# Unread bf16 products around the first layer's experts, and one row transpose moved behind the first scores

### What is the reference?

```python
x = x + L0_xattn(layernorm(x), ctx, ...)    # 3 rounds of slot attention with a GRU
x = x + L0_ffn(layernorm(x), ...)           # 8 experts, the best 2 for each row
x = x + L1_xattn(layernorm(x), ctx, ctx, mask, W_Q, W_K, W_V, W_O)   # 16 heads of 8
x = x + L1_ffn(layernorm(x), ...)           # 8 experts, the best 2 for each row

# L0_ffn, the core
hmid = relu(einsum('ceh,ehi->cei', inputs_tokens, experts_inter))
out = einsum('cei,eih->ceh', hmid, experts_out) * inputs_weights[:, :, None]
combined = zeros((T, h)).at[used_tokens].add(out.reshape(-1, h))

# L1_xattn, the core
scores = einsum('bhqd,bhkd->bhqk', q, k) / sqrt(DK)
weights = softmax(where(mask == 0, -inf, scores))
attn = einsum('bhqk,bhkd->bhqd', weights, v)
```

### What was edited?

A helper `occupy` issues a number of bf16 products, the identity against 480 columns of a constant tile, into PSUM bank 2; nothing reads what they leave there. It is called with 44 of them before the first layer's experts and with 44 behind them. The body that ended `step` becomes `transposes`; for batch 0 of the loop it is called behind the first half of the scores, and no longer at the end of `step(-1)`.

```diff
@@ -1265,8 +1265,16 @@
                 for s in range(SLOTS):
                     expert(l, E // SLOTS - 1, s, last_one=(s == SLOTS - 1))
 
+            def occupy(o, count):
+
+                for _ in range(count):
+                    pe.matmul(o[:, 0:HG * M], ident_bf[:, :], adds[:, :, :].rearrange("p j m -> p (j m)"), start=True, stop=True)
+
+            pe.wait_ge(setup_done, 2)
             pe.wait_ge(F["tot"], len(CALLS))
+            occupy(bank[2], 44)
             experts_pe(0)
+            occupy(bank[2], 44)
 
             def scores(b, half, first):
 
@@ -1322,6 +1330,8 @@
 
             def step(n):
                 round_of(n, 0)
+                if n == 0:
+                    transposes(0)
                 b = n - 1
                 if inside(b):
                     pe.wait_ge(C["nm"], b + 1)
@@ -1362,7 +1372,12 @@
                     if inside(n + 1):
                         pe.matmul(bank[4][:, QU], wT[:, W_QQ, :], x[:, HA], start=True, stop=True).then_inc(C["qv"], 1)
                 round_of(n, 1)
-                m = n + 1
+                if n != -1:
+                    transposes(n + 1)
+
+            def transposes(m):
+
+                n = m - 1
                 if -1 <= m <= B + 4:
                     if m > -1:
 
```

### Where does the old version spend its time?

The page is one execution under the profiler, slowest core; times in us unless marked ns, Lnnn a source line. Parts: engine busy times, 40 slices in busy tenths (PEclk is TensorE's granted clock), DMA queues, the critical chain, the costliest instruction groups (busy, mean ns, idle before and its releaser), DMA issues.

```text
span 797.4 us, 15777 instructions
## 1 busy us (share of the span) xinstructions
PE 696.3 (87%) x5556; PEld 508.2 (64%) x5556; DVE 502.9 (63%) x1529; ACT 402.4 (50%) x1105; POOL 409.1 (51%) x566
## 2 busy tenths in 40 slices
PE   5899998899888766399975999999999994799997
PEld 3666566556555454288861677777767773678887
DVE  4666779888888883022214678888888867723322
ACT  4778766656665413223340566666666651322232
POOL 6512123311186456810006678888877544699920
PEclk9999999999999957799995899999999997689999
DMA  8200500000011000224421011100000000224534
GB/s 192 59 13 25 198 1 1 0 2 1 2 39 41 23 20 10 56 64 119 132 72 41 23 28 32 27 23 17 13 12 13 6 2 1 79 60 119 142 100 109
DMA packets 58474, 38.21 MB, mean 48 GB/s; under 512 B 9194, under 2 KB 53924, under 8 KB 58404
## 3 DMA queue, kind: packets, MB, share of 16 engines
q1 hardware_dynamic: 52996, 31.60, 14.7%
q0 software_dynamic: 4096, 5.28, 2.4%
q10 hardware_dynamic: 1312, 0.43, 0.3%
HBM read 26.25 MB, written 14.16 MB: 51 GB/s over the span
## 4 chain that ended last, share of the span: by engine, by line
PE 63%; DVE 18%; ACT 9%; issue 4%; POOL 3%; DMA 2%; ACTq 0%; POOLq 0%; DVEq 0%
PE ps L1234 9%; PE ps L1243 9%; PE ps L1306 5%; PE ps L1290 4%; PE ps L1310 4%; PE ps L1281 3%; PE ps L1388 3%; ACT hT L730 3%; PE ps L1061 2%; PE ps L1098 2%; PE ps L1046 2%; PE ps L1442 2%; DVE mxa L1861 2%; POOL rows L505 1%; PE ps L1081 1%
## 5 line engine op out<-in xcount | busy, mean ns | idle before, releaser
L594 POOL DMA_INDIRECT yg<-res,slot_i x64 | 68.8, 1075 | 91.7 <-DMA res<-ye 75.3
L1861 DVE TENSOR_REDUCE mxa<-ps 128x8 f32<-128x960 f32 x64 | 74.1, 1157 | 39.2 <-PE ps L1290 38.9
L901 ACT ACTIVATE pT<-ps 120x1024 f32<-120x1024 f32 x64 | 65.5, 1024 | 59.8 <-PE ps L1310 59.8
L1243 PEld LDWEIGHTS ps<-w,hT 128*128 128x128 f32 x640 | 76.5, 192 | 5.1
L505 POOL DMA_INDIRECT rows<-hs,slot_i x64 | 65.7, 1026 | 22.2 <-issue 17.8
L1243 PE MATMUL ps<-w,hT 128*128 128x128 f32 x640 | 76.6, 275 | 0.0
L1306 PE MATMUL ps<-qT,kb 32*120 32x128 f32 x1024 | 73.6, 282 | 0.8 <-ACT nmr L918 0.8
L1290 PE MATMUL ps<-kb,qT 32*128 32x480 f32 x256 | 72.4, 643 | 0.0
L1306 PEld LDWEIGHTS ps<-qT,kb 32*120 32x120 f32 x1024 | 61.0, 180 | 1.7 <-ACT nmr L918 1.3
L614 POOL TENSOR_SCALAR nmh<-mk 128x480 bf16<-128x480 int32 x32 | 59.5, 1861 | 2.8
L1839 DVE TENSOR_SCALAR hT<-ps 128x320 f32<-128x320 f32 x32 | 15.7, 492 | 61.9 <-PE ps L1234 61.9
(11 more groups left out here) (270 smaller groups left out, 1844.8 us busy)
## 6 DMA issues: line engine op xcount, KB each, us to landing
res<-ye SPq DMA_DIRECT2D x16, 320.0 KB, 2.9
w<-in_L_ffn_W_dram SPq DMA_DIRECT2D x16, 256.0 KB, 3.6
c_s<-in_ctx_dram SPq DMA_DIRECT2D x12, 240.0 KB, 3.7
rows<-ye SPq DMA_DIRECT2D x8, 320.0 KB, 3.8
rowbuf<-rows SPq DMA_DIRECT2D x8, 320.0 KB, 3.9
yb<-res SPq DMA_DIRECT2D x8, 320.0 KB
xs<-in_x_dram SPq DMA_DIRECT2D x8, 256.0 KB, 7.0
w<-L_ffn_experts_inter_dram SPq DMA_DIRECT2D x8, 256.0 KB, 3.2
```

Of the source, the lines that this page charges most:

```text
L594: pool.indirect_dma_start(out=yg[v][:, k, :], out_offset=None, in_=res_d[0], in_offset=bass.IndirectOffsetOnAxis(ap=slot_i[:, k, b:b + 1], ...
L901: act.activation(pT[b % 2][0:M, 2 * half:2 * half + 2, :], ps[0:M, 2:4, :], ACT.Exp).then_inc(C["p"], 1)
L1243: last = pe.matmul(bank[6 + r // 4][:, (r % 4) * D:(r % 4 + 1) * D], hT[s][:, c, r * 128:(r + 1) * 128], w2[s][:, c, :], start=(c == 0 and ...
L1861: dve.tensor_reduce(mxa[b % 2][:, 8 * half:8 * half + 8].rearrange("p (g j) -> p g j", g=2), ps[:, 0:2, 0:HG * M].rearrange("p g (j m) -> ...
```

### How long did it take before?

| what | value |
|---|---|
| median of 3 runs | 798.9 us |
| the profiled execution's own time | 799.22 us |
| its span in the profile | 797.4 us |
| TensorE busy | 696.3 us (87%) |
| VectorE busy | 502.9 us (63%) |
| ScalarE busy | 402.4 us (50%) |
| GpSimd busy | 409.1 us (51%) |
| TensorE's share of the chain that ended last | 63% |
| VectorE's share of that chain | 18% |

### Did it help?

The kernel now needs 0.7% less time.

The changed kernel takes 793.68 us (median of 6 runs, 790.86 to 793.98) against 798.95 us for the kernel before (median of 6 runs, 797.67 to 799.68). The ratio is 0.993, with a 95% interval from 0.9914 to 0.9947: 5.3 us, or 0.7%, faster. The profiled execution took 793.15 us, its span is 791.3 us, 6.1 us under the span before.

The account below looks back on a forecast made before the run. TensorE was taken to wait for rows from DRAM, then work at half clock. Gains of 3.0 us before the experts and 5.4 us at the attention's start sum to 8.4 us: 790.5 us, range 787.5 to 795.2 us.

Parts of the forecast that it names:

- the products before the experts: Before the first layer's experts: full clock saves 2.3 us on inner products, about 0.7 on transposes, 3.0 us in all.
- the moved transpose: At the attention's start: moving the transpose lets the scores begin about 1.3 us earlier.
- the two places of the gain: Before the experts, 3.0 us, and at the attention's start, an estimated 5.4 us; 8.4 us in sum.
- weak point: Sparse stretch from second group's end to first scores: if the clock falls, only 3.0 and 1.3 us stay, 794.6 us.
- TensorE is busy without a break afterwards: Behind the attention's start: TensorE has no idle time, so the gain made up to there stays.
- The attention's start: Earlier scores through the moved transpose plus score products at full clock: together 5.4 us, an estimate.
- the first four pairs of score products: At the attention's start: at full clock they lose about half their TensorE time.
- the maxima and the gathers stay as they are: At the attention's start: VectorE's maxima between the score products and GpSimd's gathers stay, with no gain put on them.
- the 4.1 us that the prediction had put on the clock: At the attention's start: the part of the 5.4 us besides the 1.3 us of earlier scores, from full-clock score products.

### Why was the prediction right, and where its terms were off?

**The outcome and its main cause.** The kernel became 5.3 us faster. Two terms of the change are shown, 4.0 us in all in the two traces compared. The larger is the first expert at full clock: from the end of the keys to the end of the experts takes 86.31 us in place of 88.68, and with the products before the experts taken out alone it was 88.77 us again, against 86.25 us for the whole change run beside it. The other is the moved transpose, 1.6 us from the attention's first row transpose to its first value product (24.39 in place of 26.00 us); with the transpose put back alone that stretch was 25.79 us. Both are still there at the end of the attention: the time from the end of the keys to the first dispatch product, which begins to send the second layer's rows to their experts, fell from 352.64 us to 348.17 and 348.60 us in two traces of the change, but only to 351.15 us without the first products and to 349.80 us with the transpose put back.

**The time within the range, the centre too low.** The prediction said 790.5 us with a range of 787.5 to 795.2; the time is 793.68 us. The direction and the two places of the gain were right. It named a fall of the clock between the second group and the first scores as its weak point, 794.6 us in that case; the clock did fall there, and that sum was 0.9 us off. That it came so close is in part luck: the two terms brought 4.0 us, which alone would have given 795.0 us, and the other 1.3 us come from elsewhere. The prediction also held that TensorE is busy without a break afterwards. That is not so between the attention and the second layer's experts: there TensorE worked 20.42 of 26.49 us in the kernel before, at a mean clock of 0.64, and the length of this stretch varies from trace to trace by more than 4 us.

**The products before the experts: right, a little over-sized.** They were put at 3.0 us: 2.3 on the inner products, 0.7 on the transposes. The inner products went from 5.55 to 3.49 us, the transposes from 1.31 to 0.78 us, 2.6 us together, of which the stretch shows 2.4, as the scattered rows landed 0.2 us later behind the keys. That the prediction counted on the clock holding in every execution was too much. In two of the six traces with these products it fell behind them: with only these products kept, the clock was at 0.50 from 339 to 341 us, after TensorE had worked 1.35 of the 4 us behind the group, and the stretch won 0.4 us; in the kernel without the products behind the experts it won 0.7 us. What decides this is not shown: the waits behind the products were nearly the same where the clock held and where it fell.

**The attention's start: the step that failed.** It was put at 5.4 us and gave 1.6. The prediction held that with the products behind the experts (the second group) the clock stays up and the first four pairs of score products lose half their time. Two things were wrong. The clock does not stay up: TensorE is idle for 2.21 us behind these products and does little before the scores, and the clock is at 0.50 from 424 to 436 us. And for the first pair it would not have helped: with 54 products in place of 44 the clock was at 1.00 from 423 to 427 us and the stretch still took 24.43 us, because VectorE takes the first maxima only at 427.60 us, behind the third batch's gathered rows. The prediction said that the maxima and the gathers stay as they are, but did not ask whether, with the scores earlier, they would become what the start waits for. The same wait cuts the move itself: the first scores come 2.65 us sooner after the first row transpose (1.96 us, 422.12 to 424.08, in place of 4.61), the second pair 1.94 us, the first value product 1.6 us.

For the second to the fourth pair the size was about right: they take 4.2 us each at half clock and the next pair 2.9 us at full clock, so full clock would be worth at most an estimated 3.9 us there, near the 4.1 us that the prediction had put on the clock. But TensorE waits for VectorE's maxima between these pairs, and the clock was down behind the first pair even with 54 products. So what failed is the step from products ahead of the first scores to full clock in the steps behind them. Whether products in the waits between the pairs would bring the 3.9 us was not tried.

**The second group is worth next to nothing.** Without it, and with the rest of the change, the attention's start took 24.49 us against 24.39.

**What is left.** In the traced pair 1.2 us more come from a stretch that the change does not touch, from the first dispatch product to the second layer's first outer product: 26.49 us before, 25.29 after. Over eight traces, all with the same useful work there, it took 22.15 to 26.87 us, the shorter the higher its mean granted clock (0.84 and 0.63 at the two ends). TensorE's busy time there fell with it, from 21.15 to 16.12 us. That the stretch goes with the clock is shown; whether the change moves the clock there in a lasting way is open. In a second trace of the whole change it took 26.78 us, and the median then was 4.7 us under the kernel before, closer to the 4.0 us of the two terms. For the same reason it is open why the kernel without the second group had the lowest median, 791.02 us: its trace shows the 22.15 us there, and no gain where the group stood.

The totals do not tell the two terms apart. Without the first products the kernel was still only 0.8 us slower than the whole change, and 3.9 us under the kernel before, of which the move explains 1.6; with the transpose put back it was 5.7 us under it, of which the trace shows 2.8 by the end of the attention. Part of the gain in the totals thus came with each of these changes. That any shift of the work moves the clock's later course off a long case, 26.49 us in the kernel before, would fit this, but is not shown.

### What carries over to other kernels?

Filling an idle stretch with unread products pays where dense work on the same engine follows at once and is what the rest waits for: here 2.4 us of 88.7, in the executions in which the clock held until the dense work. It bought 0.1 us ahead of a pipeline's first steps, where other engines' results arrive one by one and the clock fell in the waits between the steps: there, look first at what VectorE has in front of the result that TensorE waits for. When runs of one program spread by more than the effect, compare stretches of equal work, bounded by the same instructions in both traces, before comparing totals.

### What did the runs show of the hardware?

The same stretch of work meets its changes of clock at different points. Behind the products before the experts TensorE waits 1.42 us for the rows and, after their transposes, 0.94 us for ScalarE's copy in the kernel without the products behind the experts, and 1.38 and 0.94 us in the second trace of the whole change. The first expert's inner products, in that order:

```profile
335.54 5.18 PE L1234 MATMUL ps<-rowbuf,w 128*128 128x320 f32 x12 [0.94 <-ACT rowbuf L861]
```

```profile
335.57 3.49 PE L1234 MATMUL ps<-rowbuf,w 128*128 128x320 f32 x12 [0.94 <-ACT rowbuf L861]
```

In the first the clock fell to 0.50 between 336 and 337 us, in the second it stayed at 1.00. The work from the first transposes to the experts' end took 75.81 us in each of the four traces in which the clock held, 77.50 us in both in which it fell, and 78.40 and 78.32 us in the two without these products.

In two traces of the whole change the second layer's experts begin at 693.24 and 692.57 us, and the clock after that (stretch, then busy times, granted clock, DMA share and GB/s) was, in the first:

```profile
690.00:696.00 6.00, 4.83 (x13) 3.52 (x13) 0.10 (x1) 0.88 (x3) 6.00 (x10) 0.50 0.00 0
696.00:698.00 2.00, 2.00 (x9) 1.38 (x8) 1.00 (x2) 0.94 (x2) 2.00 (x3) 0.97 0.00 0
```

and in the second:

```profile
689.00:698.00 9.00, 7.83 (x18) 5.53 (x19) 1.10 (x2) 1.82 (x4) 9.00 (x13) 0.50 0.00 0
```

The rise came about 2.9 us after the experts' begin in one and more than 5.4 us after it in the other. The Trainium skill, page "TensorE: Matmul & The Clock Gate", section "Part 1: The HAM clock gate (the "warmup" mystery)", says that the gate's timing runs free and does not start anew with a kernel, so that the point of change varies from run to run, by ±500 ns. These two traces agree that it varies, but their two points lie at least 2.5 us apart; that the timing runs free no run here shows.

The shortest time between the attention and the second layer's experts was that of the kernel without the products behind the first layer's experts. There the clock, once up, stayed at 1.00 through the same waits:

```profile
681.00:690.00 9.00, 5.95 (x40) 5.16 (x38) 8.32 (x34) 4.13 (x11) 5.11 (x6) 1.00 0.12 38
690.00:696.00 6.00, 4.77 (x21) 3.52 (x22) 1.10 (x2) 1.82 (x4) 6.00 (x9) 1.00 0.00 0
```

In the other seven traces it fell once more within the last 5 us before the second layer's experts began. That goes with the 4.7 us between the shortest and the longest time of this stretch; what decides it was not tried.
